# Filler products of TensorE in bf16 on a constant tile, from the first microsecond and between the small groups of the beginning

## The edit

The filler products multiply a constant bf16 tile, which VectorE sets first of all, in place of the fp32 identity from GpSimd. Sixteen of them run before the identity is waited for, where there were six after it. Further ones stand after the weight transposes (1), after the context transposes (2), after the fold (1), after the gates (3) and after the first transposes of xn (2). The counts before the projection, before the scores and in the last groups become 4, 6, 10 and 6, from 2, 3, 5 and 3.

```diff
+        filler = sb("filler", [P, P], BF16)
...
+        filler_ready = sem("filler_ready")
...
+            nc.vector.memset(filler[:], 1.0).then_inc(filler_ready, 1)
             layer_stats1(0)
...
             def keep_busy(n, at=warm_ps):
                 for _ in range(n):
-                    nc.tensor.matmul(at, ident[:], ident[:], start=True, stop=True)
+                    nc.tensor.matmul(at, filler[:], filler[:], start=True, stop=True)
...
+            pe.wait_ge(filler_ready, 1)
+            keep_busy(16)
             pe.wait_ge(ident_ready, 1)
-            keep_busy(6)
             pe.wait_ge(fold_w_in, 16 * 4)
             pe.wait_ge(centring_ready, 1)
             nc.tensor.matmul(wT_ps, wq_sb[:], centring[:], start=True, stop=True)
             nc.tensor.transpose(wkT_ps[:, 0:KA], wk_sb[:], ident[0:KA, 0:KA])
             pe.wait_ge(zeroed, 3)
             nc.tensor.matmul(bq_ps, bq_row[:], ones_row[:, 0:1], start=True, stop=True).then_inc(wT_ready, 1)
+            keep_busy(1)
             transpose_ctx(0)
+            keep_busy(2)
             pe.wait_ge(wT_copied, 1)
             nc.tensor.matmul(wqk_ps, wqT_sb[:], wkT_sb[:, 0:KA], start=True, stop=True)
             nc.tensor.matmul(bqk_ps, wkT_sb[:, 0:KA], wkT_sb[:, KA:KA + 1], start=True, stop=True).then_inc(folded, 1)
+            keep_busy(1)
             pe.wait_ge(route_w_in, 16)
...
             nc.tensor.matmul(gates_ps, ones_row[:], gates[:], start=True, stop=True).then_inc(gates_spread, 1)
+            keep_busy(3)
             transpose_xn(0)
+            keep_busy(2)
             pe.wait_ge(wvg_scaled, 1)
             nc.tensor.transpose(wvgT_ps, wvg_sb[:, E:XW], ident[0:KA, 0:KA]).then_inc(wvgT_done, 1)
-            keep_busy(2)
+            keep_busy(4)
             pe.wait_ge(folded_copied, 2)
             project(0)
...
-            keep_busy(3)
+            keep_busy(6)
             pe.wait_ge(consts_ready, 1)
...
                 else:
-                    keep_busy(5, tT_ps)
+                    keep_busy(10, tT_ps)
                 transpose_probs(k)
...
                 else:
-                    keep_busy(3, tT_ps)
+                    keep_busy(6, tT_ps)
```

## The program it belongs to

```python
x = x + tanh(g_xattn[0]) * xattn(layernorm(x), ctx, ctx, Wq, bq, Wk, bk, Wv, bv)
#   q, k, v = query @ Wq + bq, key @ Wk + bk, value @ Wv + bv ; softmax(q k^T) v
x = x + tanh(g_ffn[0]) * ffn(layernorm(x), Wr, br, W1, W2)
#   route = sigmoid(x @ Wr + br); e = argmax(route)
#   out = (gelu(x @ W1[e]) @ W2[e]) * max(route)
```

## Baseline

| | |
|---|---|
| median of 3 runs | 152.07 us |
| the profiled execution | 151.27 us, span 149.4 us |
| mean granted TensorE clock | 0.967 |
| busy: PE, DVE, ACT, POOL | 130.8, 96.8, 77.7, 125.6 us |
| chain that ended last: PE, POOL, issue, DVE | 46%, 36%, 7%, 5% |

### Profiler output for the unedited kernel

One profiled execution on the slowest core, in us unless ns is written; L12 is line 12 of the kernel. 1 busy time (PEld: TensorE's weight loads), 2 busy tenths in 40 slices (PEclk: granted clock), 3 DMA queues, 4 the chain that ended last, 5 costly groups with the idle time before them and its releaser, 6 DMA issues.

```text
span 149.4 us, 4240 instructions
## 1 busy us (share of the span) xinstructions
PE 130.8 (88%) x1225; PEld 117.7 (79%) x1225; DVE 96.8 (65%) x542; ACT 77.7 (52%) x174; POOL 125.6 (84%) x209
## 2 busy tenths in 40 slices
PE   5999989989989785979739999999999999999910
PEld 5968747766757674979739999989999999999910
DVE  0789999888899997787717954435555546455210
ACT  0558477695685492652622354645545554653300
POOL 6539999698988889679988989989989889889885
PEclk9999999999999997899995999999999999999996
DMA  4999999920111050401154215554111010110000
GB/s 122 235 281 274 355 341 292 247 68 24 41 54 41 20 139 24 127 22 38 38 115 106 57 44 155 146 144 129 41 53 35 27 51 18 40 53 35 30 8 0
DMA packets 20080, 15.20 MB, mean 102 GB/s; under 512 B 6606, under 2 KB 16978, under 8 KB 20058
## 3 DMA queue, kind: packets, MB, share of 16 engines
q1 hardware_dynamic: 17328, 10.59, 27.3%
q0 software_dynamic: 2272, 4.27, 8.4%
q10 hardware_dynamic: 458, 0.08, 0.3%
HBM read 10.12 MB, written 5.26 MB: 103 GB/s over the span
## 4 chain that ended last, share of the span: by engine, by line
PE 46%; POOL 36%; issue 7%; DVE 5%; DMA 3%; ACT 1%; SPq 1%; POOLq 0%; DVEq 0%
PE banks_o L1172 20%; POOL scratch L408 15%; PE banks_v L1163 10%; POOL unused L427 6%; PE bank_q L1163 5%; POOL rows L404 5%; PE bank_p L1163 4%; POOL xn L369 3%; POOL mv L362 3%; PE bank_x L1155 3%; POOL out_dram L433 3%; PE bank_s L1039 2%; DMA tok<-scratch 2%; DMA scratch<-rows,row_at 2%; DVE stats L587 1%
## 5 line engine op out<-in xcount | busy, mean ns | idle before, releaser
L1172 PE MATMUL banks_o<-w_sb,hT 128*128 x312 | 42.1, 280 | 0.4 <-issue 0.2
L1172 PEld LDWEIGHTS banks_o<-w_sb,hT 128*128 128x128 f32 x312 | 38.6, 195 | 1.1 <-issue 0.9
L408 POOL DMA_INDIRECT scratch<-rows,row_at x32 | 31.5, 985 | 5.8 <-issue 5.3
L905 DVE SCALAR_TENSOR_TENSOR tok<-banks_o,tok 128x128 f32<-128x128 f32 x39 | 13.7, 351 | 30.2 <-PE banks_o L1172 29.1
L427 POOL MEMSET unused<- 128x400 f32 x64 | 29.4, 460 | 0.1
L480 ACT COPY w_now<-w_sb 128x512 f32 x39 | 23.7, 611 | 4.6 <-issue 4.6
L433 POOL DMA_INDIRECT out_dram<-tok,token_at x22 | 21.5, 978 | 3.7 <-issue 3.1
L1163 PE MATMUL banks_v<-toknT,w_now 128*128 128x128 f32 x160 | 21.5, 278 | 0.0
L894 DVE TENSOR_SCALAR tokn<-tok 128x128 f32<-128x128 f32 x39 | 18.2, 466 | 3.5 <-DMA tok<-scratch 3.5
L1163 PEld LDWEIGHTS banks_v<-toknT,w_now 128*128 128x128 f32 x160 | 19.9, 196 | 0.0
L433 POOL DMA_INDIRECT out_dram<-tok x17 | 16.7, 982 | 2.9 <-issue 2.4
(11 more groups left out here) (162 smaller groups left out, 254.9 us busy)
## 6 DMA issues: line engine op xcount, KB each, us to landing
tok<-scratch SPq DMA_DIRECT2D x39, 66.0 KB, 2.3
x_all<-in_x_dram SPq DMA_DIRECT2D x8, 256.0 KB, 4.5
w_sb<-in_L_ffn_W_dram SPq DMA_DIRECT2D x1, 2048.0 KB, 10.7
ctx<-in_ctx_dram SPq DMA_DIRECT2D x8, 128.0 KB, 4.3
scratch<-pad_rows SPq DMA_DIRECT2D x1, 528.0 KB, 17.4
scratch<-rows,row_at POOLq DMA_INDIRECT x32, 2.6
out_dram<-tok,token_at POOLq DMA_INDIRECT x22
out_dram<-tok POOLq DMA_INDIRECT x17
```

Of the source, the lines that this page charges most:

```text
L408: nc.gpsimd.indirect_dma_start(out=scratch, out_offset=bass.IndirectOffsetOnAxis(ap=row_at[:, g * GT + t:g * GT + t + 1], axis=0), in_=row ...
L905: nc.vector.scalar_tensor_tensor(out=tok[j][:, 0:D], in0=y_ps[j % 2], scalar=tok[j][:, SCALE:TOKEN], in1=tok[j][:, 0:D], op0=ALU.mult, op1 ...
L1172: last = nc.tensor.matmul(y_ps[j % 2], hT[j % DEEP][:, c * P:(c + 1) * P], w2_sb[:, bass.ds(w_at[j] + c * D, D)], start=(c == 0), stop=(c ...
```

## Expected

The prediction took a chain of small steps between engines, with TensorE's fillers in it, to bound the start. Gains of 0.3, 0.15 and 0.4 us less about 0.3 us summed to 0.5 us sooner: 151.6 us, range 149.9 to 153.7.

## Measured

New time over old: 1.0232, so slower.

The changed kernel took 154.09 us (median of 10 runs, 153.47 to 154.8), the kernel before beside it 152.52 us (median of 10, 150.06 to 155.01). The ratio is 1.0232, with a 95% interval of 1.018 to 1.0283: slower, though whether by more than 2% isn't settled.

A forecast was written before the change was run, and what follows sets the result against it.

The forecast's parts named there:

- The sum, 0.5 us faster: Whole kernel: gains at the fold, before the projection and before the scores, less the new groups' cost, make 0.5 us sooner.
- The chain through projection and scores: Up to the first scores at 11.22 us: small steps between engines include TensorE's fillers; a shifted start should mostly reach the end.
- The fold 0.3 us sooner: Weight fold after the opening: sixteen bf16 products at 120 ns end before the weights land, so it starts about 0.3 us sooner.
- Shorter fillers ahead of the projection (0.15 us) and of the scores (0.4 us): Fillers there ended after their inputs xnT (9.04 against 8.77) and qT (11.29 against 10.81); shortening them gains 0.15 and 0.4 us.
- New small groups cost 0.3 us: Filler groups newly placed between the small steps ahead of the first scores: they cost back about 0.3 us.
- The late fillers bring little: Shorter fillers of groups 6 and 7 bring little, since TensorE then waits 0.85 us for VectorE anyway.
- The way to slower: Opening: fillers end near 2.5 us, TensorE idles until about 4, stays at half speed; 2 to 3 us more, 154.5 us; slower by over 2%: 0.13.
- The rivals: Against the short opening with its idle gap: bf16 products as such don't raise the clock, or new groups lengthen the chain; no chances given.

## Afterwards

### Why the prediction was wrong

The main cause: the opening became too short. Sixteen bf16 products take 1.89 us, end at 2.95 and leave TensorE idle until the weight fold at 4.22. The clock then rises only about 13.3 us instead of about 6.4, every TensorE step between takes up to twice its time (projection 2.05 us against 1.10), the first scores start 2.60 us later, and the profiled run ends 2.8 us later. Changing only the opening shows it. With 36 bf16 products there the kernel took 151.7 us (ratio to the kernel before 1.0062) and with six fp32 products 151.08 us (1.0035), against 154.09 (1.0232) with sixteen; with 28, seven of twelve runs were at 149.98 to 151.09.

The shift of 2.8 us is that between two profiled runs; the medians lie 1.57 us apart (154.09 and 152.52). The kernel before has such times of its own: on one chip nine of its 21 runs took 154.11 to 156.24 us. The forecast counted from its median of 152.07 as if it were one outcome. By these times the change made certain what had been occasional.

- **The sum, 0.5 us faster: wrong, and this is the step that failed.** It took for granted that TensorE gets up to speed as early as before, and put the length of the opening, which the change cut by a third, at nothing. With the clock late the first scores started 2.60 us later instead of 0.5 us sooner.
- **The chain through projection and scores, in which the fillers were to stand: wrong where the clock rises early.** With the six fp32 products at the opening and all else as changed the first scores start 0.43 us sooner than before, and still the time is no better (ratio 1.0035, 0.9984 to 1.0086). There, as in the kernel before, the chain that ended last runs from the context transposes through ScalarE's copy of them to VectorE and GpSimd. That copy started at 6.60 us before, at 6.38 with the six fp32 products and at 6.81 with 36 bf16 ones, and the first scatter of rows followed it: 28.56, 28.34 and 28.77, while the scores started at 11.22, 10.79 and 11.22. So the 0.15 and 0.4 us could hardly reach the end even at full clock: of the 0.43 us only the 0.22 of the copy reached the scatters. With the clock late the chain does pass through the projection and the scores, as the forecast had it.
- **The fold 0.3 us sooner: wrong.** It started at 4.22 against 4.26. The fillers before had hidden its real wait: with four fp32 products at the opening the profile names the load of bq as what ends the wait. Taking products away ahead of a load that lands at almost the same moment gave 0.04 us.
- **Shorter fillers ahead of the projection (0.15 us) and of the scores (0.4 us): right in direction, but bound to the full clock.** With the six fp32 products at the opening the projection started at 8.80 against 8.92, and the scores 1.99 us behind it against 2.30. In the changed kernel it was 10.46, and 3.36.
- **New small groups cost 0.3 us: too low at half the clock.** Without them the scores started at 13.25 against 13.82, 0.57 us, though the fold had begun 0.12 later.
- **The late fillers bring little: right, but that part of the kernel is not free of the clock.** In the changed kernel the granted clock read 0.61 and 0.54 from 54 to 58 us, yet the first expert tile was 2.81 us late, no more than the scatters long before. In the kernel without the new groups it read 0.50 from 54 to 64, and there the first expert tile came 0.92 us later behind the scatters than in the changed kernel.
- **The way to slower was the right one, with the wrong chance.** The prediction described it (fillers that end near 2.5 us, idle until about 4, half speed, 2 to 3 us more, 154.5 us), and measured was 154.09, with fillers that end at 2.95. That the time came so close is partly luck, since the 2 to 3 us were added to a median that mixes both outcomes. It stood under a chance of 0.13 for slower, although the rows spoke for it: the changed opening was to take 1.9 us in place of 2.93 and to stop well ahead of the fold. The clock was treated as a risk beside the sum, when raising it early is what the opening is there for.

The rivals fell. Four fp32 products with nearly the same length and the same gap took 154.8 us, so it is not that the products are in bf16. Without the new groups it was 153.89 us, so it is not those.

Still open: whether the idle gap or the shortness of the work ahead of it matters more. 24 bf16 products with next to no gap, from 1.63 to 4.35, took 152.47 us once and 154.12 to 155.07 three times. With 28 from 1.06, also without a gap, it was seven to five. No run here has a long opening followed by a gap. Open too is whether the new small groups help to raise the clock once the opening is long enough: the six fp32 products with them behind gave ten runs out of ten up to 152.29, and without them, in the kernel before, twelve of 21 up to 152.75.

### What to carry to other kernels

Count fillers that are there to raise TensorE's clock by the time they last, not by their number. At the low clock one more fp32 product on 128x128 took 0.43 us here (six took 2.93, four 2.08) and one more bf16 product 0.107 (28 took 3.17, sixteen 1.89), so doubling the count while going to bf16 halves the time. Let them reach to the first real work; 28 products, which just did, gave low times in seven of twelve runs. A little beyond it did no harm here: with 36 products the fold started 0.66 us later than with sixteen and the scores 2.60 us sooner, and all four runs were at 151.4 to 152.15. But neither that kernel nor the one with six fp32 products was faster than the kernel before, so the best that longer openings did was to take the times above 153 us away.

Ask the profile which chain ended last before adding up what shorter fillers give: 0.43 us won at the scores was 0.22 at the scatters. Time such a change in many runs and look at their spread, since one profile shows only one outcome of the clock.

### What the runs showed of the hardware

TensorE's clock seems to rise early in some executions of one kernel and late in others. On one chip 21 runs of the kernel before fell into twelve from 149.88 to 152.75 us and nine from 154.11 to 156.24. The profiles give the link: in the three whose projection took 1.10 us the execution took 150.89, 151.27 and 151.51 us, in the five whose projection took 1.90 or 2.05 us it took 154.08 to 155.07. Each is of another kernel, and no profile shows the kernel before in its upper group, so for one kernel the link is inferred. It is not the whole spread: the twelve range over 2.9 us themselves, and on a second chip eleven runs lay between 149.84 and 153.7 with no such step. A second low stretch of the clock, from about 54 us, went with another 0.9 us in two of the profiled runs; whether it makes the rest of the spread is open. What the change did was to make times of 153.47 us and more certain (10 of 10 runs), and the six fp32 products with the new groups behind them did the same for those up to 152.29 (10 of 10).

The Trainium skill, TensorE: Matmul & The Clock Gate, Part 1, says that the array starts with half of its clock gated off until activity releases it, and that the point of release differs from run to run. The traces agree with the first: in all eight the first products of the span run at half speed, and the shorter times come at about 5.7 us at the earliest. The second is what the times of the kernel before suggest, with 4.0 us, 2.6% of the time, between the medians of its two groups (151.1 and 155.07).

Between 4.22 and 10.46 us of the changed kernel TensorE is recorded as busy all but without a break (2.00 us of 2.00 from 6 to 8 and from 8 to 10), in groups of one to four passes, and the projection behind them takes 2.05 us: the clock is still low. In this trace work of that kind did not do what 2.90 us of fp32 products or 4.02 us of bf16 products in one piece did in two others. No run here tells whether their size, their kind (many are transposes) or the short waits between them make the difference.

The granted clock of the profile read 1.00 from 10 to 12 us in both kernels, with a projection of 2.05 us in one and 1.10 in the other. The same page of the Trainium skill warns, in its caveats on the trace (Part 1, "Seeing it yourself"), against trusting the clock events of a trace one by one; this case bears that out for the first microseconds. The durations of products of equal shape told the truth.
